# One copy of 1024 columns for a unit's eight transposed tiles, in six of eight batches of an attention block

## The chip, the cores and the metric

The kernel runs on one core of one Trainium2 chip. The metric is the device time of one execution in microseconds (us), from the profiler and from the runs' own timing. The engines are named as the profile names them: PE (matrix engine) and PEld (its weight loads), DVE (vector), ACT (scalar), POOL (general purpose) and SP (which issues the DMAs). L1985 is line 1985 of the kernel before.

## The reference, cut to what matters

Eight batches of 1024 nodes with 128 features go through two blocks. Block 1 is a graph attention. Block 2, where the change lies, is a graph convolution, an attention of four heads and a feed-forward layer:

```python
h  = relu(_layernorm((L_norm @ x) @ Wc + bc, g1, be1))
x1 = h + x
q, k, v = (x1 @ Wq), (x1 @ Wk), (x1 @ Wv)        # 4 heads of 32
scores = jnp.where(adjacency > 0, q @ k.T / sqrt(32), -1e9)
attn = softmax(scores); o = attn @ v             # 1024 x 1024 for each head
x2 = _layernorm(x1 + o @ Wo + bo, g2, be2)
out = _layernorm(x2 + gelu(x2 @ W1 + b1) @ W2 + b2, g3, be3)
```

## The kernel before, in words

Block 2 works on one batch after the other (`batches`, 0 to 7). A batch has 32 units: a unit is one tile of 128 rows of one head's attention matrix, 128 x 1024. All is in f32. The engines run programs of their own, each written out unit by unit in `body`, and meet by semaphores alone. For each unit:

- PE multiplies the scores of two units at a time (`scores_pair`, L1974) into banks 0 to 3 of the accumulator memory.
- DVE adds the mask and takes the row minimum (`low_unit`, L1795, 128x1024) and writes `prob`, which has four slots.
- ACT takes the exponential in place, with the row sum (`exp_unit`, L1645).
- PE transposes the unit's eight 128x128 tiles (`transpose_unit`, L1985): the first four, the low half, into bank 4 (`BANK_T`), the other four, the high half, into bank 5. Each half ends in a signal of its own (`tlo_ready`, `thi_ready`).
- One copy of 128x512 takes bank 4 to `pt` (`evac_lo`: L1655 on ACT, L1804 on DVE) and another one bank 5 (`evac_hi`: L1666 on ACT, L1813 on DVE). They count `ptlo_done` and `pthi_done`. There is one pair of transpose banks: the next unit's low half waits for the low copy of this unit, its high half for the high copy.
- After each eight units PE multiplies `pt` with the values (`values_piece`, L2001) in two pieces.

Which engine copies a half is a table: 19 of the 32 low halves are ACT's (`LO_BY_SCALAR`), and all high halves but 8 (`HI_BY_VECTOR`). In step u of a batch PE has, in this order, the scores of units u and u+1 (if u is even), a list of side steps (`BESIDE`), the transposes of unit u-2, a values piece if one is due, and more side steps. ACT has the exponential of unit u-1, side steps (`ASIDE`), the copies of unit u-2 and, in four steps of 32, `copy_out` (L1675). DVE has the mask of unit u (for the pairs in `PAIRED`, of u and u+1), side steps, the copies of unit u-2, and side steps. The side steps are the rest of block 2 for the batch before (`rt`, `wo`, `x2t`, `w1`, `w2`) and the batch after (`h1t`, `g`, `ag`, `x1t`, `q`, `k`, `v`). Those that matter below: `h1t0` and `h1t1` are transposes whose copies on ACT (L362) free the products `g0` and `g1` on PE (L458); `w10` to `w13` are products (L1949) whose results ACT takes with a Gelu (L1639), after a load of its table; `rden` is a reciprocal on DVE (L1761).

```python
for half, (free, ready) in enumerate(((ptlo_done, tlo_ready), (pthi_done, thi_ready))):
    if not isinstance(U, int) or U >= 1:
        pe.wait_ge(free, U * 1)
    for q in range(HT):
        ...
    ins.then_inc(ready, 1)
```

Of the kernel before, what the change touches and what calls it, by code (L numbers as in the profile page):

```python
# [9 lines left out]
ACT = mybir.ActivationFunctionType  # L10
AX = mybir.AxisListType

P = 128
B, N, D, H = 8, 1024, 128, 4
T = N // P
# [81 lines left out]
def across(vec):  # L97
# [24 lines left out]
}  # L122
BESIDE_LAST = {
# [14 lines left out]
LO_BY_SCALAR = (4, 5, 6, 7, 9, 10, 11, 13, 14, 16, 17, 18, 20, 22, 25, 28, 29, 30, 31)  # L138
HI_BY_VECTOR = (1, 10, 12, 15, 17, 23, 24, 29)
PAIRED = (0, 2, 4, 10, 12, 13)  # L140
LO_LAST = (0, 1, 2, 4, 5, 6, 7, 8, 9, 11, 13, 14, 15, 16, 17, 18, 20, 21, 22, 23, 24, 25, 26, 28, 30)
HI_LAST = (0, 3, 9, 13, 15, 17, 19, 21, 25, 29)
PAIRED_LAST = (0, 2, 4, 5, 13)
# [1117 lines left out]
def block2(nc, x1_dram, kept_dram, out, banks, shared, prep):  # L1261
    with ExitStack() as ctx:
# [82 lines left out]
        res = hid[:, 1, :].rearrange("p (t d) -> p t d", t=T)  # L1345
        def tables(bt):

            keep = lambda s: s in PREP2 or bt > 0
            pick = lambda source: {u: [[s for s in half if keep(s)] for half in source.get(u, ([], []))] for u in range(UNITS)}
            return pick(BESIDE_LAST if bt == END else BESIDE), pick(ASIDE_LAST if bt == END else ASIDE)  # L1350

        def kind_of(s):

# [31 lines left out]
        def bank_order():  # L1385

            last, before = {}, {}

            def take(name, bank, freed_by):

                if name not in before:
                    before[name] = last.get(bank)
                    last[bank] = freed_by

            def take_final(s):

                bank = FINAL_BANK[s[2:]]
                if bank < BANK_T:
                    last.setdefault(bank, (low_done, B * UNITS))
                if BANK_T <= bank < BANK_O:  # L1400
                    last.setdefault(bank, ((ptlo_done, pthi_done)[bank - BANK_T], B * UNITS))
                take(s, bank, final_freed(s))

            for bt in range(B):
                table = tables(bt)[0]
                for u in range(UNITS):
                    for half in (0, 1):
                        if half == 1:
                            found = quarters(u, AV_AT[0])
                            if found and (bt > 0 or not found[1]):  # L1410
                                q, ago = found
                                g = (bt - ago) * (T // QT) + q
                                take(("O", g), BANK_O, (oT_done, g + 1))
                            if bt == END and u == UNITS - 1:
                                take(("O", B * (T // QT) - 1), BANK_O, (e_on, len(FINAL_PIECES)))
                        for s in table[u][half]:
                            if s.startswith("f_"):
                                take_final(s)
                                continue
                            if s not in BANKED and s not in CONV:  # L1420
                                continue
                            n = bt + 1 if s in PREP2 or s in CONV else bt - 1
                            name = s[:3] + "a" if s in CONV else s
                            whole = s[:3] if s in CONV else s
                            take((name, n), number(whole), P2.freed(whole, n) if s in PREP2 else freed(whole, n))
            for s in TAIL_PE:
                if s.startswith("f_"):
                    take_final(s)
            return before
# [20 lines left out]
        def quarters(u, at):  # L1450
# [4 lines left out]
                        return q, ago  # L1455
            return None

        def low_by_scalar(n, u):

            return u in (LO_LAST if n == END else LO_BY_SCALAR)  # L1460

        def high_by_scalar(n, u):

            return u not in (HI_LAST if n == END else HI_BY_VECTOR)

        block = ctx.enter_context(nc.Block())

# [160 lines left out]
        def _(act):  # L1628
# [17 lines left out]
                                     scale=-1.0, accum_out=den[:, par, u:u + 1]).then_inc(exp_done, 1)  # L1646

            def evac_lo(bt, u):
                q, i, h = u // QU, u % QU // H, u % H
                act.wait_ge(tlo_ready, bt * UNITS + u + 1)  # L1650
                g = bt * (T // QT) + q
                if u % QU == 0 and (not isinstance(g, int) or g >= 2):

                    act.wait_ge(av_done, g - 1)
                nc.scalar.activation(pt[:, q % 2, 0:HT, h, P * i:P * (i + 1)],  # L1655
                                     banks[:, BANK_T, :].rearrange("p (t n) -> p t n", t=HT), ACT.Copy)\
                    .then_inc(ptlo_done, 1)

            def evac_hi(bt, u):
                q, i, h = u // QU, u % QU // H, u % H  # L1660
                act.wait_ge(thi_ready, bt * UNITS + u + 1)
                g = bt * (T // QT) + q
                if u % QU == 0 and (not isinstance(g, int) or g >= 2):

                    act.wait_ge(av_done, g - 1)
                nc.scalar.activation(pt[:, q % 2, HT:T, h, P * i:P * (i + 1)],  # L1666
                                     banks[:, BANK_T + 1, :].rearrange("p (t n) -> p t n", t=HT), ACT.Copy)\
                    .then_inc(pthi_done, 1)

            def copy_out(bt, q):  # L1670
# [77 lines left out]
        def _(dve):  # L1748
# [47 lines left out]
                                               ALU.add, ALU.min, ntop[:, u:u + 1]).then_inc(low_done, 1)  # L1796

            def evac_lo(bt, u):
                q, i, h = u // QU, u % QU // H, u % H
                dve.wait_ge(tlo_ready, bt * UNITS + u + 1)  # L1800
                g = bt * (T // QT) + q
                if u % QU == 0 and (not isinstance(g, int) or g >= 2):
                    dve.wait_ge(av_done, g - 1)
                nc.vector.tensor_copy(pt[:, q % 2, 0:HT, h, P * i:P * (i + 1)],  # L1804
                                      banks[:, BANK_T, :].rearrange("p (t n) -> p t n", t=HT)).then_inc(ptlo_done, 1)

            def evac_hi(bt, u):
                q, i, h = u // QU, u % QU // H, u % H
                dve.wait_ge(thi_ready, bt * UNITS + u + 1)
                g = bt * (T // QT) + q  # L1810
                if u % QU == 0 and g >= 2:
                    dve.wait_ge(av_done, g - 1)
                nc.vector.tensor_copy(pt[:, q % 2, HT:T, h, P * i:P * (i + 1)],  # L1813
                                      banks[:, BANK_T + 1, :].rearrange("p (t n) -> p t n", t=HT)).then_inc(pthi_done, 1)

            def final_stats(i, src_done):

# [65 lines left out]
            def body(bt, par, bk):  # L1883
                table = tables(bt)[1]

                def aside(half, u):
                    for s in table[u][half]:
                        if s.startswith("f_"):
                            final_step(s[2:-1], int(s[-1]))
                        else:  # L1890
                            P2.dve_step(s, bt + 1, bank_of(s)) if s in PREP2 else post_step(s, bt - 1, 1 - par)

                for u in range(UNITS):
                    paired = u // 2 in (PAIRED_LAST if bt == END else PAIRED)
                    if u % 2 == 0 or not paired:
                        low_unit(bt, u)
                    if u % 2 == 0 and paired:
                        low_unit(bt, u + 1)
                    aside(0, u)
                    if bk != 0 or u >= 2:  # L1900
                        if not low_by_scalar(*late(bt, u, 2)):
                            evac_lo(*late(bt, u, 2))
                        if not high_by_scalar(*late(bt, u, 2)):
                            evac_hi(*late(bt, u, 2))
                    aside(1, u)
# [13 lines left out]
        def _(pe):  # L1919
# [57 lines left out]
            def transpose_unit(bt, u):  # L1977
                U = bt * UNITS + u
                pe.wait_ge(exp_done, U + 1)
                for half, (free, ready) in enumerate(((ptlo_done, tlo_ready), (pthi_done, thi_ready))):  # L1980
                    if not isinstance(U, int) or U >= 1:
                        pe.wait_ge(free, U * 1)
                    for q in range(HT):
                        t = HT * half + q
                        ins = nc.tensor.transpose(banks[:, BANK_T + half, P * q:P * (q + 1)],  # L1985
                                                  prob[:, u % SLOTS, P * t:P * (t + 1)], ident[:, :])
                    ins.then_inc(ready, 1)

            def values_piece(bt, q, par, k):

                g = bt * (T // QT) + q
                if k == 0:
                    pe.wait_ge(ptlo_done, bt * UNITS + (q + 1) * QU)
                    pe.wait_ge(pthi_done, bt * UNITS + (q + 1) * QU)
                    if before["O", g] is not None:

# [10 lines left out]
            def values_tile(i):  # L2007

                q = T // QT - 1
                pe.wait_ge(ptlo_done, END * UNITS + q * QU + H * (i + 1))  # L2010
                pe.wait_ge(pthi_done, END * UNITS + q * QU + H * (i + 1))
                if i == 0:

# [115 lines left out]
```

## Time and profile before

| | |
|---|---|
| median of 3 runs | 1204.25 us (1203.71 to 1204.42) |
| the profiled execution, its own time | 1205.89 us |
| its span, first to last instruction | 1204.1 us |
| PE busy over the span | 1127.3 us (94%) |
| DVE busy | 813.0 us (68%) |
| ACT busy | 791.2 us (66%) |
| POOL busy | 535.9 us (45%) |

The rows of the trace that are used further down are times from the start of the span. A row of the timeline has its start, its length, the engine, line, operation, output and inputs, and in brackets the idle time of the engine ahead of it with what ended it; instructions of one kind in a row are merged (x8). Block 2 begins near 416 us. Its batches 1 to 6 repeat one pattern of 97.8 us each, so that a row of batch 4 (803 to 901 us) stands for the same one in the other five.

### The profile page before, as it was taken

To read this page: it belongs to the slowest core of one execution; us is meant where nothing else is said; L and a number is where in the kernel's file an instruction comes from. 1 tells how busy PE (TensorE), PEld (TensorE's weight loads), DVE (VectorE), ACT (ScalarE), POOL (GpSimd) and SP (SyncE) were. 2 spreads that over 40 slices of the span, in tenths; PEclk is the share of its full clock that TensorE was granted. 3 is DMA by queue.
4 is the path that set the end of the run, shared out by engine and by line. 5 is a ranking of instruction groups with operands and counts; after the bars stand their busy time and mean duration, and the time that the engine had idled before them with its cause. 6 is when DMAs were issued, how large, how long until landed. Compare 5 with 4: busy or idle time off the path is not lost.

```text
span 1204.1 us, 25642 instructions
## 1 busy us (share of the span) xinstructions
PE 1127.3 (94%) x10166; PEld 748.6 (62%) x10166; DVE 813.0 (68%) x1701; ACT 791.2 (66%) x1444; POOL 535.9 (45%) x835
## 2 busy tenths in 40 slices
PE   4699999999999889999999999999999999999996
PEld 3355565665566466576667668657657666766554
DVE  4876786676666557665785676675676578567686
ACT  4345545554632377877795796886787779578774
POOL 2433333343333034156437626555555643763451
PEclk9799999999999999999999999999999999999999
DMA  7001011011000300200400210130030040021010
GB/s 217 2 19 36 2 36 35 1 36 53 1 19 19 79 1 13 68 2 1 115 2 1 68 48 2 36 80 2 24 92 2 1 114 2 1 62 54 1 37 18
DMA packets 64214, 42.27 MB, mean 35 GB/s; under 512 B 2272, under 2 KB 61024, under 8 KB 64096
## 3 DMA queue, kind: packets, MB, share of 16 engines
q1 hardware_dynamic: 64096, 40.64, 12.4%
q8 instruction: 81, 1.33, 0.5%
q14 instruction: 37, 0.30, 0.1%
HBM read 21.76 MB, written 12.58 MB: 29 GB/s over the span
## 4 chain that ended last, share of the span: by engine, by line
PE 50%; ACT 9%; DVE 3%; POOL 1%; issue 1%; DMA 0%; DVEq 0%; SPq 0%
PE banks L1985 15%; PE banks L2001 9%; PE banks L1974 9%; PE banks L466 6%; ACT prob L1645 4%; PE banks L458 2%; PE banks L494 2%; PE banks L1957 2%; ACT pt L1655 1%; PE banks L451 1%; DVE prob L1795 1%; PE banks L1949 1%; PE banks L1941 1%; ACT pt L1666 1%; ACT L1639 1%
## 5 line engine op out<-in xcount | busy, mean ns | idle before, releaser
L1795 DVE CUSTOM_DVE_ANT_0 prob<-banks,off 128x1024 f32<-128x1024 f32 x256 | 306.5, 1219 | 106.2 <-PE banks L1974 105.7
L1645 ACT ACTIVATE prob<-prob,ntop 128x1024 f32<-128x1024 f32 x256 | 295.4, 1154 | 13.5 <-DVE ntop L1795 12.5
L1985 PEld LDWEIGHTS banks<-ident,prob 128*128 128x128 f32 x2048 | 226.3, 142 | 112.6 <-issue 61.3
L1985 PE MATMUL banks<-ident,prob 128*128 128x128 f32 x2048 | 274.4, 277 | 12.9 <-ACT pt L1655 10.9
L1655 ACT ACTIVATE pt<-banks 128x512 f32<-128x512 f32 x158 | 94.3, 597 | 91.4 <-PE banks L1985 90.8
L1974 PE MATMUL banks<-qk 32*128 32x512 f32 x512 | 145.6, 645 | 5.1 <-DVE ntop L1795 3.3
L780 POOL TENSOR_SCALAR z<-z 128x1024 bf16<-128x1024 bf16 x64 | 67.1, 1048 | 163.8 <-DVE z L964 163.4
L1161 PE MATMUL banks<-hT 128*128 128x512 f32 x256 | 125.7, 615 | 5.4 <-ACT prob L855 3.9
L855 ACT ACTIVATE prob<-banks,nmax 128x1024 f32<-128x1024 f32 x64 | 71.2, 1112 | 85.8 <-DVE nmax L976 85.7
L1974 PE MATMUL banks<-kswap,qswap 32*128 32x512 f32 x448 | 126.2, 640 | 0.0
L1184 PE MATMUL banks<-pt,hrow 128*128 128x512 f32 x256 | 121.4, 600 | 0.0
L2001 PE MATMUL banks<-pt,vrow 128*32 128x256 f32 x1984 | 119.9, 382 | 0.0
L1666 ACT ACTIVATE pt<-banks 128x512 f32<-128x512 f32 x190 | 113.9, 600 | 7.3 <-PE banks L1985 7.3
L964 DVE SCALAR_TENSOR_TENSOR z<-banks,off 128x1024 bf16<-128x1024 f32 x64 | 77.9, 1218 | 51.7 <-PE banks L1161 51.7
L970 DVE CUSTOM_DVE_ANT_0 banks<-banks,z 128x1024 f32<-128x1024 f32 x64 | 78.8, 1231 | 29.8 <-POOL z L780 29.8
L466 PEld LDWEIGHTS banks<-parts,adjT 128*128 128x128 fp8e4 x1536 | 87.9, 98 | 5.4 <-issue 4.9
L466 PE MATMUL banks<-parts,adjT 128*128 128x128 bf16 x1536 | 91.1, 219 | 0.0
L2001 PEld LDWEIGHTS banks<-pt,vrow 128*32 128x32 f32 x1984 | 58.1, 109 | 42.2 <-issue 10.3
L1804 DVE COPY pt<-banks 128x512 f32<-128x512 f32 x98 | 67.4, 688 | 24.0 <-PE banks L1985 23.7
L1172 PEld LDWEIGHTS banks<-ident,prob 128*128 128x128 f32 x512 | 59.4, 142 | 26.3 <-issue 22.3
L1161 PEld LDWEIGHTS banks<-hT 128*128 128x128 f32 x256 | 45.9, 194 | 46.1 <-issue 41.0
L1172 PE MATMUL banks<-ident,prob 128*128 128x128 f32 x512 | 67.6, 275 | 6.0 <-DVE pt L985 3.9
(204 smaller groups left out, 1762.4 us busy)
## 6 DMA issues: line engine op xcount, KB each, us to landing
xin<-in_x SPq DMA_DIRECT2D x8, 512.0 KB, 5.5
pt<-in_adj SPq DMA_DIRECT2D x8, 512.0 KB, 10.3
h1x<-after_block SPq DMA_DIRECT2D x8, 512.0 KB, 4.5
x_of_two_batches<-h1x SPq DMA_DIRECT2D x8, 512.0 KB, 3.2
after_block<-xn SPq DMA_DIRECT2D x7, 512.0 KB, 3.5
qswap<-qk SPq DMA_DIRECT2D x14, 256.0 KB, 3.8
hid<-x_of_two_batches SPq DMA_DIRECT2D x7, 512.0 KB, 5.2
hid<-after_block SPq DMA_DIRECT2D x7, 512.0 KB, 4.0
```

What stands on the lines that cost most here:

```text
L466: ins = nc.tensor.matmul(bank[:, P * q:P * (q + 1)], adjT[:, j, P * t:P * (t + 1)], gparts[part][:, j, :], start=(j == 0 and part == 0), s ...
L970: nc.vector.tensor_tensor_reduce(scores[u % 2], scores[u % 2], z[:, u % 2, :], 1.0, -3.0e38, ALU.add, ALU.max, top[:, u:u + 1]).then_inc(t ...
L1161: ins = nc.tensor.matmul(scores[u % 2][:, HALF * k:HALF * (k + 1)], hT[:, par, P * u:P * (u + 1)], hT[:, par, HALF * k:HALF * (k + 1)], st ...
L1172: ins = nc.tensor.transpose(banks[:, BANK_T + half, P * q:P * (q + 1)], prob[:, u % 2, P * t:P * (t + 1)], ident[:, :])
L1184: ins = nc.tensor.matmul(obank, hrow[:, par, j, :], pt[:, gpar, j, :], start=(j == 0), stop=(j == T - 1))
L1645: nc.scalar.activation(prob[:, u % SLOTS, :], prob[:, u % SLOTS, :], ACT.Exp, bias=ntop[:, u:u + 1], scale=-1.0, accum_out=den[:, par, u:u ...
L1655: nc.scalar.activation(pt[:, q % 2, 0:HT, h, P * i:P * (i + 1)], banks[:, BANK_T, :].rearrange("p (t n) -> p t n", t=HT), ACT.Copy)\
L1666: nc.scalar.activation(pt[:, q % 2, HT:T, h, P * i:P * (i + 1)], banks[:, BANK_T + 1, :].rearrange("p (t n) -> p t n", t=HT), ACT.Copy)\
L1795: nc.vector.tensor_tensor_reduce(prob[:, u % SLOTS, :], scores[u % 2], off[:, u // H, :], 1.0, 3.0e38, ALU.add, ALU.min, ntop[:, u:u + 1]) ...
L1974: ins = nc.tensor.matmul(banks[:, 2 * a + k, :], q, keys, start=True, stop=True, tile_position=(r, 0))
L1985: ins = nc.tensor.transpose(banks[:, BANK_T + half, P * q:P * (q + 1)], prob[:, u % SLOTS, P * t:P * (t + 1)], ident[:, :])
L2001: ins = nc.tensor.matmul(banks[HD * h:HD * (h + 1), BANK_O, 0:QN], vrow[:, par, j, HD * h:HD * (h + 1)], pt[:, q % 2, j, h, :], start=(j = ...
```

## The change: one copy for both transpose banks, batches 1 to 6

In batches 1 to 6 (`IN_ONE`) a unit has no low copy. Its high copy starts at bank 4 instead of bank 5, has 1024 columns, and is on the engine that had the low copy (`high_by_scalar` returns `low_by_scalar`). It waits for `thi_ready`, all eight transposes. It counts `pthi_done` only. PE's low half waits for that same count (`lower_free`), that is for the whole copy of the unit before. Batches 0 and 7 have empty lists (`IN_ONE_FIRST`, `IN_ONE_LAST`) and keep two copies; the tables `BESIDE_FIRST`, `ASIDE_FIRST`, `LO_FIRST`, `HI_FIRST` and `PAIRED_FIRST` hold for batch 0 what was picked from the common ones.

```diff
+IN_ONE = tuple(range(32))
+IN_ONE_FIRST = ()
+IN_ONE_LAST = ()
...
+        def in_one(n, u):
+
+            return u in (IN_ONE_FIRST if n == 0 else IN_ONE_LAST if n == END else IN_ONE)
+
+        def in_two(U):
+
+            return sum(not in_one(n, u) for n in range(B) for u in range(UNITS) if n * UNITS + u < U)
+
+        def lower_free(U):
+
+            return (pthi_done, U) if in_one((U - 1) // UNITS, (U - 1) % UNITS) else (ptlo_done, in_two(U))
...
         def high_by_scalar(n, u):
 
-            return u not in (HI_LAST if n == END else HI_BY_VECTOR)
+            if in_one(n, u):
+                return low_by_scalar(n, u)
+            return u not in (HI_FIRST if n == 0 else HI_LAST if n == END else HI_BY_VECTOR)
...
             def evac_lo(bt, u):
+                if in_one(bt, u):
+                    return
...
-                nc.scalar.activation(pt[:, q % 2, HT:T, h, P * i:P * (i + 1)],
-                                     banks[:, BANK_T + 1, :].rearrange("p (t n) -> p t n", t=HT), ACT.Copy)\
+                t, k = (0, BANK_T) if in_one(bt, u) else (HT, BANK_T + 1)
+                nc.scalar.activation(pt[:, q % 2, t:T, h, P * i:P * (i + 1)],
+                                     banks[:, k:BANK_T + 2, :].rearrange("p k (t n) -> p (k t) n", t=HT), ACT.Copy)\
...
                 for half, (free, ready) in enumerate(((ptlo_done, tlo_ready), (pthi_done, thi_ready))):
-                    if not isinstance(U, int) or U >= 1:
-                        pe.wait_ge(free, U * 1)
+                    if U >= 1:
+                        pe.wait_ge(*lower_free(U)) if half == 0 else pe.wait_ge(free, U)
...
-                    pe.wait_ge(ptlo_done, bt * UNITS + (q + 1) * QU)
+                    pe.wait_ge(ptlo_done, in_two(bt * UNITS + (q + 1) * QU))
```

DVE's `evac_hi` is changed as ACT's is.

## Rows read from the trace of the kernel before

**Rows 1.** Busy time in one batch: stretch, PE, PEld, DVE, ACT, POOL, clock, DMA

```profile
803.30:901.10 97.80, 95.37 (x964) 66.25 (x961) 65.14 (x130) 75.69 (x140) 54.18 (x85) 1.00 0.13 36
```

**Rows 2.** Timeline around units 28 to 31 of batch 4, 0 and 1 of batch 5

```profile
893.51 1.09 PE L1985 MATMUL banks<-ident,prob 128*128 128x128 f32 x8
...
894.58 0.59 ACT L1655 ACTIVATE pt<-banks 128x512 f32<-128x512 f32 x1
...
895.05 0.60 ACT L1666 ACTIVATE pt<-banks 128x512 f32<-128x512 f32 x1
...
895.31 1.07 PE L1985 MATMUL banks<-ident,prob 128*128 128x128 f32 x8 [0.70 <-ACT pt L1655]
...
896.41 0.69 DVE L1813 COPY pt<-banks 128x512 f32<-128x512 f32 x1 [0.39 <-PE banks L1985]
...
897.41 1.06 PE L1985 MATMUL banks<-ident,prob 128*128 128x128 f32 x8
...
899.03 1.07 PE L1985 MATMUL banks<-ident,prob 128*128 128x128 f32 x8 [0.55 <-ACT pt L1655]
...
901.13 1.07 PE L1985 MATMUL banks<-ident,prob 128*128 128x128 f32 x8
...
903.99 1.09 PE L1985 MATMUL banks<-ident,prob 128*128 128x128 f32 x8
```

**Rows 3.** All copies of a form over the whole run: count, busy us, mean ns

```profile
L1655 ACT ACTIVATE pt<-banks 128x512 f32<-128x512 f32 x158 | 94.3, 597 | 91.4 <-PE banks L1985 90.8
...
L855 ACT ACTIVATE prob<-banks,nmax 128x1024 f32<-128x1024 f32 x64 | 71.2, 1112 | 85.8 <-DVE nmax L976 85.7
...
L1675 ACT ACTIVATE oT<-banks 128x256 f32<-128x256 f32 x31 | 11.9, 384 | 34.9 <-PE banks L2001 34.9
...
L964 DVE SCALAR_TENSOR_TENSOR z<-banks,off 128x1024 bf16<-128x1024 f32 x64 | 77.9, 1218 | 51.7 <-PE banks L1161 51.7
L1804 DVE COPY pt<-banks 128x512 f32<-128x512 f32 x98 | 67.4, 688 | 24.0 <-PE banks L1985 23.7
```

**Rows 4.** Timeline of PE, batch 4: transposes of units 1 to 3, 6, 7, 22, 23

```profile
806.16 1.09 PE L1985 MATMUL banks<-ident,prob 128*128 128x128 f32 x8
...
808.25 1.09 PE L1985 MATMUL banks<-ident,prob 128*128 128x128 f32 x8
...
811.63 1.04 PE L1985 MATMUL banks<-ident,prob 128*128 128x128 f32 x8
...
821.39 1.04 PE L1985 MATMUL banks<-ident,prob 128*128 128x128 f32 x8
...
823.16 1.04 PE L1985 MATMUL banks<-ident,prob 128*128 128x128 f32 x8
...
876.82 1.04 PE L1985 MATMUL banks<-ident,prob 128*128 128x128 f32 x8
...
878.66 1.04 PE L1985 MATMUL banks<-ident,prob 128*128 128x128 f32 x8
```

**Rows 5.** Timeline of DVE, batch 4, ahead of unit 2's low copy

```profile
808.06 0.34 DVE L1761 RECIPROCAL rden<-den 128x32 f32<-128x32 f32 x1
...
809.54 1.22 DVE L1795 CUSTOM_DVE_ANT_0 prob<-banks,off 128x1024 f32<-128x1024 f32 x1
...
810.68 0.69 DVE L1804 COPY pt<-banks 128x512 f32<-128x512 f32 x1
```

**Rows 6.** Timeline, batch 4: unit 4 and h1t1's copy; unit 14 and w12

```profile
814.60 1.04 PE L1985 MATMUL banks<-ident,prob 128*128 128x128 f32 x8
...
816.21 0.60 ACT L362 ACTIVATE fT<-banks 128x512 f32<-128x512 f32 x1
...
849.25 1.09 PE L1985 MATMUL banks<-ident,prob 128*128 128x128 f32 x8
...
850.91 1.15 ACT L1645 ACTIVATE prob<-prob,ntop 128x1024 f32<-128x1024 f32 x1
...
855.82 1.98 PE L1949 MATMUL banks<-fTq,w_sb 128*128 128x512 f32 x4 [0.95 <-ACT hid L1639]
```

More of the change, by code:

```diff
@@ L122 @@
 }
+BESIDE_FIRST = {
+    5: (["h1t0"], []), 6: (["h1t1"], ["g0", "g1"]), 10: ([], ["ag0a", "ag0b", "ag0c", "ag0"]), 13: ([], ["ag1a"]),
+    15: (["ag1b", "ag1c"], ["ag1"]), 22: (["x1t0"], ["x1t1"]), 23: (["q0"], []), 24: (["k0"], ["v0"]),
+    25: ([], ["v1", "q1"]), 26: (["k1"], []),
+}
+ASIDE_FIRST = {
[4 rows of a table added]
+    26: (["k1"], ["qstack"]), 29: ([], ["kstack"]),
+}
 BESIDE_LAST = {
@@ L140 @@
 PAIRED = (0, 2, 4, 10, 12, 13)
+LO_FIRST = (4, 5, 6, 7, 9, 10, 11, 13, 14, 16, 17, 18, 20, 22, 25, 28, 29, 30, 31)
+HI_FIRST = (1, 10, 12, 15, 17, 23, 24, 29)
+IN_ONE = tuple(range(32))
+IN_ONE_FIRST = ()
+IN_ONE_LAST = ()
+PAIRED_FIRST = (0, 2, 4, 10, 12, 13)
 LO_LAST = (0, 1, 2, 4, 5, 6, 7, 8, 9, 11, 13, 14, 15, 16, 17, 18, 20, 21, 22, 23, 24, 25, 26, 28, 30)
@@ L1346, in tables @@
         def tables(bt):
-            keep = lambda s: s in PREP2 or bt > 0
-            pick = lambda source: {u: [[s for s in half if keep(s)] for half in source.get(u, ([], []))] for u in range(UNITS)}
-            return pick(BESIDE_LAST if bt == END else BESIDE), pick(ASIDE_LAST if bt == END else ASIDE)
+            pick = lambda first, steady, end: {u: (first if bt == 0 else end if bt == END else steady).get(u, ([], []))
+                                               for u in range(UNITS)}
+            return pick(BESIDE_FIRST, BESIDE, BESIDE_LAST), pick(ASIDE_FIRST, ASIDE, ASIDE_LAST)
         def kind_of(s):
@@ L1400, in take_final @@
                 if BANK_T <= bank < BANK_O:
-                    last.setdefault(bank, ((ptlo_done, pthi_done)[bank - BANK_T], B * UNITS))
+                    last.setdefault(bank, (lower_free(B * UNITS), (pthi_done, B * UNITS))[bank - BANK_T])
                 take(s, bank, final_freed(s))
@@ L1456, in quarters @@
             return None
+        def in_one(n, u):
[4 more added lines that the diff above has]
+            return (pthi_done, U) if in_one((U - 1) // UNITS, (U - 1) % UNITS) else (ptlo_done, in_two(U))
         def low_by_scalar(n, u):
-            return u in (LO_LAST if n == END else LO_BY_SCALAR)
+            return u in (LO_FIRST if n == 0 else LO_LAST if n == END else LO_BY_SCALAR)
         def high_by_scalar(n, u):
-            return u not in (HI_LAST if n == END else HI_BY_VECTOR)
+            if in_one(n, u):
+                return low_by_scalar(n, u)
+            return u not in (HI_FIRST if n == 0 else HI_LAST if n == END else HI_BY_VECTOR)
         block = ctx.enter_context(nc.Block())
@@ L1798, in evac_lo @@
             def evac_lo(bt, u):
+                if in_one(bt, u):
+                    return
                 q, i, h = u // QU, u % QU // H, u % H
@@ L1812, in evac_hi @@
                     dve.wait_ge(av_done, g - 1)
-                nc.vector.tensor_copy(pt[:, q % 2, HT:T, h, P * i:P * (i + 1)],
-                                      banks[:, BANK_T + 1, :].rearrange("p (t n) -> p t n", t=HT)).then_inc(pthi_done, 1)
+                t, k = (0, BANK_T) if in_one(bt, u) else (HT, BANK_T + 1)
+                nc.vector.tensor_copy(pt[:, q % 2, t:T, h, P * i:P * (i + 1)],
+                                      banks[:, k:BANK_T + 2, :].rearrange("p k (t n) -> p (k t) n", t=HT)).then_inc(pthi_done, 1)
             def final_stats(i, src_done):
@@ L1893, in body @@
                 for u in range(UNITS):
-                    paired = u // 2 in (PAIRED_LAST if bt == END else PAIRED)
+                    paired = u // 2 in (PAIRED_FIRST if bt == 0 else PAIRED_LAST if bt == END else PAIRED)
                     if u % 2 == 0 or not paired:
@@ L2009, in values_tile @@
                 q = T // QT - 1
-                pe.wait_ge(ptlo_done, END * UNITS + q * QU + H * (i + 1))
+                pe.wait_ge(ptlo_done, in_two(END * UNITS + q * QU + H * (i + 1)))
                 pe.wait_ge(pthi_done, END * UNITS + q * QU + H * (i + 1))
```

4 rows, old and new, of the table ASIDE_FIRST are left out of this document.

## The prediction

> **What bounds the kernel now.** I read the busy times by batch first. In one of the six batches that the change touches PE is busy for 95.37 us of 97.80, ACT for 75.69 and DVE for 65.14 [rows 1]: PE sets the pace, and 2.43 us of idle time is all that a batch has to take up delays of PE. Next the timeline of the transposes, the one place where the copies meet PE. Units 29 and 31 show it: PE sits idle for 0.70 and 0.55 us until a copy of ACT has emptied the low bank [rows 2]. So the copies hold PE up already, here through ACT, which at the end of a batch runs exponentials and copies without a break. What the reader is to see is the distance from the end of one unit's eight transposes to the start of the next unit's. It is 0.56 us for units 30 to 31 (897.41 + 1.06 = 898.47, then 899.03), 0.71 for 28 to 29, 1.03 for 29 to 30 [rows 2]. Such short distances are possible because the two banks are emptied apart: the low half of the next unit starts while the high copy of this one still runs. Last I read the forms of the copies, for the price of a longer one.
>
> **The change, part by part.** It removes 32 copies of 512 columns in each of six batches, doubles the length of the other 32, and makes two waits later. The copy waits for eight transposes instead of four, and the next unit's first transpose waits for the whole copy.
>
> *Length of a copy.* No copy of 1024 columns from the accumulator memory is in the trace. On ACT 256 columns take 384 ns and 512 take 597 [rows 3], 0.83 ns a column, which gives 1.02 us for 1024. From below it is bounded by two copies of 512 at the 0.47 us in which they follow each other (894.58 to 895.05 [rows 2]): 0.94. From above by the exponential of 1024 columns from the same memory, 1.11 [rows 3]. I take 1.02, as it comes from plain copies. A copy frees the engine for the next instruction 0.12 us before its end (0.59 - 0.47), so it holds ACT for 0.90 where the pair held it for 0.94. On DVE 512 columns take 0.69, and 1024 columns of another operation from the same memory 1.22 [rows 3]; I take 1.22, with 1.14 until the next instruction (809.54 to 810.68 [rows 5]). So a whole copy is hardly cheaper than the pair. The gain of the change is 0.04 us of ACT a unit, where PE is the bound, and I cost it at nothing.
>
> *The turnaround.* A copy that waits starts 0.03 us after the last transpose (unit 29: 895.31 + 1.07 = 896.38, DVE at 896.41), and the transposes that wait for a copy start 0.14 after its end (unit 28: 894.58 + 0.59 = 895.17, unit 29 at 895.31) [rows 2]. So from the end of one unit's transposes to the start of the next ones no less than 0.03 + 1.02 + 0.14 = 1.19 us can pass with a copy on ACT, and 0.03 + 1.22 + 0.14 = 1.39 with one on DVE. Where the distance now is shorter, PE stops for the difference. Behind its wait stand the scores of the next pair, the values piece and the side steps, so all of PE's work moves. Per batch (the engine by `LO_BY_SCALAR`):
>
> - 28 to 29, ACT: 0.71, so +0.48. 29 to 30: 1.03, +0.16. 30 to 31: 0.56, +0.63. 31 to 0: 899.03 + 1.07 to 901.13 is 1.03, +0.16 [rows 2]. Together 1.43.
> - 1 to 2, DVE: 806.16 + 1.09 to 808.25 is 1.00, +0.39 [rows 4]. A pair of scores alone lies in it, and four more links have the same 1.00: 27 to 28 on DVE, +0.39; 7 to 8, 9 to 10 and 25 to 26 on ACT, +0.19 each. Together 1.35.
> - 6 to 7, ACT: 821.39 + 1.04 to 823.16 is 0.73, +0.46. 22 to 23: 876.82 + 1.04 to 878.66 is 0.80, +0.39 [rows 4]. Together 0.85.
> - 2 to 3, DVE, by its queue. Unit 1's copy now starts at 806.16 + 1.09 + 0.03 = 807.28 and holds DVE until 808.42; the reciprocal and two masks behind it take the 2.62 us from 808.06 to 810.68 [rows 5], so unit 2's copy starts at 811.04 and ends at 812.26, and unit 3 can start at 812.40 instead of 811.63 [rows 4]. That is 0.77, of which 0.39 was counted with unit 2: +0.38.
> - `g1`, by ACT's queue: the copy of `h1t1` stands behind unit 4's copies. That copy now starts at 814.60 + 1.04 + 0.03 = 815.67 and holds ACT until 816.57; `h1t1` started at 816.21 [rows 6]. PE has nothing else ahead of `g1`: +0.36.
> - 14 to 15, ACT: unit 15 now follows closely, and PE would lose 0.85. But PE next waits 0.95 us for a Gelu ahead of `w12` [rows 6], which takes that up; what stays is ACT's own delay on the way to the Gelu. Unit 14's copy starts at 849.25 + 1.09 + 0.03 = 850.37 and holds ACT until 851.27, and the exponential behind it began at 850.91 [rows 6]: +0.36.
>
> The sum is 1.43 + 1.35 + 0.85 + 0.38 + 0.36 + 0.36 = 4.73 us a batch, 28.4 us for six. The other links cost nothing, as a values piece, a convolution or side steps lie between the transposes: the commonest distance among them is 1.79 (901.13 + 1.07 to 903.99 [rows 2]), over both turnarounds. If a side step there were not enough cover, a link would cost 0.1 or so.
>
> *Moved engines.* Eight high copies of a batch go from ACT to DVE and three the other way. DVE has 32 us free in a batch [rows 1]; except in the link 2 to 3 I cost this at nothing, and price it at up to 0.5 us in a place where a mask is late. Semaphores, the code of batches 0 and 7, DMAs, SP and POOL are not moved: nothing. PE's clock stays: a hole of 0.95 us in each batch leaves it at 1.00 [rows 1, 6], and the new ones are shorter.
>
> From the rows alone, then: 1205.89 + 28.4 = 1234.3 us for the profiled execution. That one stands 1.64 above the median of the runs shown, so I forecast 1204.25 + 28.4 = 1232.6.
>
> The trace has ACT at three quarters busy and PE idle behind its copies [rows 1, 2]. The Trainium skill, Perfetto Trace Analysis, section "Optimizing Scalar/DVE Operations", says for such a case that breaking up instructions may let work complete sooner, where the engine is not saturated but causes bubbles elsewhere. The change does the reverse; by that half of the rule the time rises, as in the sum.
>
> **The rivals.**
>
> *A, the relief of ACT decides: faster.* Around the turn of a batch PE waits for ACT, not the other way [rows 2]. From unit 27's high copy to unit 0's, ACT has nine half copies at 0.47 us, 4.23; afterwards four whole ones at 0.90, 3.60, as units 27 and 0 go to DVE. That is 0.63 us a batch, 3.8 for six: 1200.5. It decides if the banks are free again before ACT's queue lets the next transposes go. Against it: the distance of 0.56 us from unit 30 to 31 can't hold a copy of even 0.94. The same section of the Trainium skill says that grouping into larger operations can improve throughput if the engine is saturated; that is this rival, and ACT has that for some ten units of 32 only.
>
> *B, the delays are taken up: slower by less.* PE's 2.43 us of idle time a batch [rows 1] could all swallow delay, where I let it do so once. Then 4.73 - 2.43 = 2.30 a batch, 13.8 for six: 1218. Against it: most of that idle time is itself a wait for a copy (0.70 and 0.55), which is inside the distances counted.
>
> *C, nothing in it:* the transposes of a unit could start late for other reasons (the exponential) in all links. Then 1204. The brackets that name a copy [rows 2] speak against it.
>
> **How the numbers follow.** Forecast 0.82, a still dearer turnaround 0.03, B 0.08, A 0.05, C 0.02. The unknowns: ACT's copy between 0.94 and 1.11 moves eleven terms by -0.08 to +0.09, which is -5.3 to +5.9 us for six batches. The three terms by queues (1.10 a batch, 6.6 in all) may be taken up; the hand-over of 0.17 rests on two rows, and 0.05 more of it on twelve links is 3.6. So the range is 1232.6 - 11.9 to 1232.6 + 9.5: 1221 to 1242. A measurement here tells about 0.2%, 2.4 us, from no change. Faster 0.05 (A), same 0.02 (C), slower 0.93.
>
> **What would show it.** In batches 1 to 6: 19 copies of 128x1024 on ACT near 1.02 us and 13 on DVE near 1.22; the batch near 102.5 us long with PE's busy time still near 95; waits of PE's transposes for the copies in some ten units, the distances 28 to 29 up to 31 to 0 all near 1.19; 1 to 2 and 27 to 28 near 1.39; batches 0 and 7 as before. A batch under 99 us would make the forecast wrong, and distances under 1.1 would say that the whole copy is not what PE waits for.

## The result

| | before | after |
|---|---|---|
| median of 3 runs | 1204.25 us | 1233.12 us (1231.74 to 1234.04) |
| ratio to before, 95% interval | | 1.0237 (1.0217 to 1.0257) |
| profiled execution, its span | 1205.89, 1204.1 us | 1231.74, 1229.9 us |
| one of batches 1 to 6 | 97.83 us | 102.57 us |

The kernel is 28.9 us slower by the medians; 28.4 were forecast. A batch is measured from unit 1's transposes to the next batch's: 806.16 to 903.99 before [rows 2, 4], 817.91 to 920.48 in the rows below. Six times 4.74 us is 28.4. The spans of the two profiled executions differ by 25.8 only, since unit 0 of batch 0 starts at 416.85 us in the one after and at 419.27 in the one before: block 1, which is unchanged, was 2.4 us shorter in that execution. Its length differs from one execution to the next (416.93, 418.50 and 419.67 in three of the kernels below), and the batches hardly do: each of the six is 102.57 us within 0.02.

The page of the kernel after, its head and engines (compare the table of before), and the busy times of one batch [rows 1]:

```profile
span 1229.9 us, 25426 instructions
...
PE 1131.7 (92%) x10166; PEld 747.8 (61%) x10166; DVE 825.2 (67%) x1653; ACT 775.6 (63%) x1300; POOL 536.2 (44%) x835
```

```profile
815.10:917.60 102.50, 96.19 (x960) 66.18 (x961) 67.16 (x122) 73.02 (x116) 54.23 (x85) 1.00 0.13 35
```

PE's work hardly changed (95.37 to 96.19 us busy) while the batch grew by 4.7: PE now has 6.3 us of idle time in a batch where it had 2.4. ACT is relieved by 2.7 us a batch and DVE has 2.0 more; neither shows in the time of a batch. The granted clock stays at 1.00, the upper of its two levels (2.4 GHz).

What PE waits for in that batch of the kernel after (who waits, for whom, us, times, longest), and the new copies by form:

```profile
PE banks L2023 <- ACT pt L1701: 3.7, 5, 1.2
PE banks L2023 <- DVE pt L1851: 0.7, 2, 0.3
PE banks L1987 <- ACT hid L1671: 0.6, 1, 0.6
PE banks L476 <- ACT fT L380: 0.4, 1, 0.4
```

```profile
L1701 ACT ACTIVATE pt<-banks 128x1024 f32<-128x1024 f32 x114 | 116.4, 1021 | 105.9 <-PE banks L2023 102.3
L1851 DVE COPY pt<-banks 128x1024 f32<-128x1024 f32 x78 | 95.4, 1224 | 31.5 <-PE banks L2023 31.5
```

The copies cost what was forecast, 1.021 us on ACT and 1.224 on DVE (1.02 and 1.22). The waits of the transposes (L2023, L1985 before) for copies are what has grown: two of them with 1.25 us before (0.70 + 0.55 [rows 2]), seven with 4.4 us (3.7 + 0.7) after.

The timeline of the kernel after, at the turn from batch 4 to batch 5, from unit 27's copy to unit 1 of batch 5, answers to [rows 2]:

```profile
907.17 1.23 DVE L1851 COPY pt<-banks 128x1024 f32<-128x1024 f32 x1 [0.52 <-PE banks L2023]
...
908.54 1.06 PE L2023 MATMUL banks<-ident,prob 128*128 128x128 f32 x8 [0.34 <-DVE pt L1851]
...
909.64 1.02 ACT L1701 ACTIVATE pt<-banks 128x1024 f32<-128x1024 f32 x1 [0.83 <-PE banks L2023]
910.56 1.14 ACT L1677 ACTIVATE prob<-prob,ntop 128x1024 f32<-128x1024 f32 x1
...
910.81 1.06 PE L2023 MATMUL banks<-ident,prob 128*128 128x128 f32 x8 [1.21 <-ACT pt L1701]
...
911.91 1.02 ACT L1701 ACTIVATE pt<-banks 128x1024 f32<-128x1024 f32 x1
...
913.08 1.07 PE L2023 MATMUL banks<-ident,prob 128*128 128x128 f32 x8
...
914.18 1.02 ACT L1701 ACTIVATE pt<-banks 128x1024 f32<-128x1024 f32 x1
...
915.35 1.06 PE L2023 MATMUL banks<-ident,prob 128*128 128x128 f32 x8 [1.21 <-ACT pt L1701]
...
917.62 1.07 PE L2023 MATMUL banks<-ident,prob 128*128 128x128 f32 x8
...
920.48 1.09 PE L2023 MATMUL banks<-ident,prob 128*128 128x128 f32 x8
```

Read it as a chain that goes back and forth: transposes end at 909.60, the copy starts at 909.64, ends at 910.66, the next transposes start at 910.81, and so on, four times with 2.27 us each. The distance from one unit's transposes to the next is 1.21 in all four links, where it was 0.71, 1.03, 0.56 and 1.03 [rows 2]. ACT, which bounded this stretch before, now waits for PE: 0.83 us ahead of the first of these copies, and about 0.1 us ahead of each of the next three. It is a close second there, as one copy and one exponential take 2.16 of the 2.27 us (909.64 to 911.80).

All links of a batch that moved by 0.1 us or more, from the rows of the transposes as in that example. "Later" is how much further apart the starts of the two units' transposes are:

| link | engine of the copy | distance before | after | later | forecast |
|---|---|---|---|---|---|
| 28 to 29, 29 to 30 | ACT | 0.71, 1.03 | 1.21, 1.21 | 0.47, 0.17 | 0.48, 0.16 |
| 30 to 31, 31 to 0 | ACT | 0.56, 1.03 | 1.21, 1.21 | 0.66, 0.17 | 0.63, 0.16 |
| 1 to 2, 27 to 28 | DVE | 1.00, 1.00 | 1.41, 1.41 | 0.41, 0.41 | 0.39, 0.39 |
| 7 to 8, 9 to 10, 25 to 26 | ACT | 1.00 each | 1.21 each | 0.23, 0.20, 0.20 | 0.19 each |
| 6 to 7, 22 to 23 | ACT | 0.73, 0.80 | 1.21, 1.21 | 0.48, 0.40 | 0.46, 0.39 |
| 2 to 3 | DVE | 2.29 | 2.57 | 0.25 | 0.38 |
| 4 to 5 (`g1`) | ACT | 2.72 | 3.09 | 0.37 | 0.36 |
| 14 to 15, then 15 to 16 | ACT, DVE | 0.34, 5.90 | 1.21, 5.41 | 0.87, -0.49 | together 0.36 |

These make 4.80; the other links differ by 0.08 or less and take 0.06 off.

### The profile page after: what moved, and what is told of

Same layout as the page of the kernel before. It is cut to its first block, busy times and chain, and to the rows that moved or that the text cites. A ratio compares the mean times of both kernels' runs of the same rounds, so it can differ in the third digit from the quotient of the medians.

```text
span 1229.9 us, 25426 instructions
## 1 busy us (share of the span) xinstructions
PE 1131.7 (92%) x10166; PEld 747.8 (61%) x10166; DVE 825.2 (67%) x1653; ACT 775.6 (63%) x1300; POOL 536.2 (44%) x835
## 4 chain that ended last, share of the span: by engine, by line
PE 51%; ACT 8%; DVE 4%; issue 2%; POOL 1%; DMA 0%; DVEq 0%; SPq 0%; ACTq 0%
PE banks L2023 18%; PE banks L2039 9%; PE banks L2012 8%; PE banks L484 6%; ACT pt L1701 3%; PE banks L512 2%; ACT prob L1677 2%; PE banks L1995 2%; PE banks L469 2%; PE banks L476 1%; DVE pt L1851 1%; PE banks L1987 1%; ACT L1671 1%; DVE prob L1830 1%; PE banks L1979 1%
## 5 line engine op out<-in xcount | busy, mean ns | idle before, releaser
L2023 PEld LDWEIGHTS banks<-ident,prob 128*128 128x128 f32 x2048 | 224.7, 141 | 142.2 <-issue 102.1
L2023 PE MATMUL banks<-ident,prob 128*128 128x128 f32 x2048 | 274.1, 277 | 36.4 <-ACT pt L1701 22.3
L1701 ACT ACTIVATE pt<-banks 128x1024 f32<-128x1024 f32 (+1 forms) x160 | 144.0, 900 | 110.5 <-PE banks L2023 106.9
L1851 DVE COPY pt<-banks 128x1024 f32<-128x1024 f32 (+1 forms) x96 | 107.8, 1123 | 36.2 <-PE banks L2023 36.0
L884 ACT ACTIVATE pt<-banks 128x512 f32<-128x512 f32 x64 | 38.1, 596 | 46.9 <-PE banks L1190 46.8
```

Source lines behind the costliest of these rows:

```text
L1701: nc.scalar.activation(pt[:, q % 2, t:T, h, P * i:P * (i + 1)], banks[:, k:BANK_T + 2, :].rearrange("p k (t n) -> p (k t) n", t=HT), ACT.C ...
L1851: nc.vector.tensor_copy(pt[:, q % 2, t:T, h, P * i:P * (i + 1)], banks[:, k:BANK_T + 2, :].rearrange("p k (t n) -> p (k t) n", t=HT)).then ...
```

## The experiments

My theory: the time goes into the turnaround of the single pair of banks. Copy and transposes can no longer overlap, and where the next unit's transposes came sooner than the turnaround allows, PE stops. Rival 1: the longer copies and their move between the engines cost by themselves, about evenly over the units. Rival 2: PE's later wait alone is the loss, whenever the copy starts.

**Far and near links.** The new kernel with one copy in some units only; in the others two copies as before.

```diff
-IN_ONE = tuple(range(32))
+IN_ONE = (0, 3, 5, 8, 10, 11, 12, 13, 15, 16, 17, 18, 19, 21, 23, 24, 26)
```

> One copy only in the 17 units after which the next unit's transposes come 1.4 us or more later in the kernel before (0, 3, 5, 8, 10 to 13, 15 to 19, 21, 23, 24, 26 of batches 1 to 6); the other 15 keep two. My theory (the loss is the turnaround of the one pair of banks, in the links that are too short for it): 1204 to 1206 us, as before; at most unit 0's longer copy on DVE delays a mask and costs 0.2 us a batch. Rival 1 (the longer copies and their move between the engines cost by themselves, about evenly): 28.9 x 17/32 = 15 us more, 1219.

Measured: 1207.61 us against 1204.37 of before, ratio 1.0027 (1.0017 to 1.0037); a batch is 98.20 us.

```diff
-IN_ONE = tuple(range(32))
+IN_ONE = (1, 2, 4, 6, 7, 9, 14, 20, 22, 25, 27, 28, 29, 30, 31)
```

> One copy only in the other 15 units (1, 2, 4, 6, 7, 9, 14, 20, 22, 25, 27 to 31 of batches 1 to 6). My theory: all of the loss, 1231 to 1234 us. Rival 1 (evenly over the units): 28.9 x 15/32 = 13.5 more, 1218.

Measured: 1232.82 us, ratio 1.0235 (1.0220 to 1.0251); a batch is 102.56 us. So 15 units have all of the loss and 17 nearly none of it. Rival 1 falls: copies of the same length cost nothing in one place and 0.66 us in another. The far units' small loss is above the 1204 to 1206 expected. By the batches it is 0.37 us each, 2.2 in all, where 0.2 a batch was allowed for; 0.36 of it lies in one link, 2 to 3. The timeline of the kernel with the 17 far units, ahead of unit 3 of batch 4:

```profile
806.30 1.22 DVE L1830 CUSTOM_DVE_ANT_0 prob<-banks,off 128x1024 f32<-128x1024 f32 x1
...
807.56 1.15 ACT L1677 ACTIVATE prob<-prob,ntop 128x1024 f32<-128x1024 f32 x1 [1.03 <-DVE ntop L1830]
...
808.70 3.17 ACT L375 ACTIVATE h1x<-h1x,nmr_ln,rstd_ln 128x128 f32<-128x128 f32 x8
...
812.02 0.63 PE L469 MATMUL banks<-ident,h1x 128*128 128x128 f32 x4 [0.32 <-ACT h1x L375]
```

Unit 0's longer copy on DVE makes the mask of unit 3 late, ACT waits 1.03 us for it, eight small activations (L375) stand behind that on ACT, and PE waits 0.32 us for the last of them. To try that reading, unit 0 went back to two copies:

```diff
-IN_ONE = (0, 3, 5, 8, 10, 11, 12, 13, 15, 16, 17, 18, 19, 21, 23, 24, 26)
+IN_ONE = (3, 5, 8, 10, 11, 12, 13, 15, 16, 17, 18, 19, 21, 23, 24, 26)
```

> One copy in 16 units of batches 1 to 6 (the 17 far ones without unit 0). My theory, with unit 0's copy on DVE as the cause of the 0.36 us a batch that the 17 cost: 1204.3 us, no difference, batch 97.83 us. Rival 1 (the copies' length by itself): 1206 or more.

Measured: 1205.15 us against 1204.52, ratio 1.0004 (0.9996 to 1.0013); a batch is 97.84 us, and no link differs by more than 0.01 from before. Sixteen units with one copy are free, and bring nothing.

**One wait at a time.** The kernel before, two copies; only the waits are moved, in batches 1 to 6.

```diff
                     if not isinstance(U, int) or U >= 1:
                         pe.wait_ge(free, U * 1)
+                    if half == 0 and UNITS < U <= END * UNITS:
+                        pe.wait_ge(pthi_done, U)
```

> The kernel before with two copies, but in batches 1 to 6 a unit's first transpose waits for both copies of the unit before. My theory, by the timeline of before: a link gets the high copy's end + 0.14 us: 28 to 29 +0.48, 30 to 31 +0.29 on top, 27 to 28 +0.20, 7 to 8 +0.15, 6 to 7 +0.09, 22 to 23 +0.07, 1 to 2 +0.03, and 14 to 15 is taken up by the Gelu: 1.3 us a batch, 8 in all, 1212 us. Rival 2 (PE's later wait alone is the whole loss): 1230 to 1234. Rival 1: 1204.

Measured: 1210.82 us, ratio 1.0050 (1.0035 to 1.0065); a batch is 98.77 us, 0.94 more. Rival 2 falls. The 1.3 forecast was too much, mainly since it counted the 0.18 of link 27 to 28 again in link 28 to 29, which moved by 0.30 and not 0.48; another 0.09 is in link 7 to 8 (0.06 for 0.15).

```diff
-                act.wait_ge(tlo_ready, bt * UNITS + u + 1)
+                act.wait_ge(thi_ready if 0 < bt < END else tlo_ready, bt * UNITS + u + 1)
...
-                dve.wait_ge(tlo_ready, bt * UNITS + u + 1)
+                dve.wait_ge(thi_ready if 0 < bt < END else tlo_ready, bt * UNITS + u + 1)
```

> The kernel before with two copies and its early wait of PE, but in batches 1 to 6 the low copy starts only after all eight transposes. My theory: the turnaround becomes 0.03 + 0.60 + 0.14 = 0.77 us on ACT, which costs 30 to 31 +0.21, 28 to 29 +0.06, 6 to 7 +0.04, and 0.43 or less each by the queues at g1, at the Gelu and at link 2 to 3 (+0.31): 1.5 us a batch, 9 in all, 1213 us. Rival 2 (PE's later wait alone): 1204. Rival 1: 1204.

Measured: 1215.22 us, ratio 1.0091 (1.0074 to 1.0108); a batch is 99.69 us, 1.86 more. The turnaround of a low copy on ACT is 0.78 us in the links 6 to 7, 28 to 29 and 30 to 31 (0.77 expected). The 1.5 expected was 0.36 too little. Link 23 to 24, which the estimate had left out, has 0.38: there PE waits for an ACT copy of the `v` product that stands behind unit 22's copies. Link 2 to 3 has 0.19 of the 0.31 expected.

Both edits together:

> Two copies on their engines of before, but with both waits of the change: the low copy starts after all eight transposes, and the next unit's first transpose waits for both copies (batches 1 to 6). My theory: the turnaround is the product of the two waits together, not of the copy's length; ACT's pair takes 0.03 + 0.47 + 0.60 + 0.14 = 1.24 us, 0.04 more than the one copy, while the pairs on two engines (27, 29) take about 0.9: some 4.9 us a batch, 1230 to 1236 us. If the two waits only added up (0.94 and 1.86 us a batch by the distances in the two runs that had one of them): 2.8 a batch, 1221. Rival 1 (length and engine of the copies): 1204.

Measured: 1233.93 us, ratio 1.0240 (1.0227 to 1.0254); a batch is 102.65 us, 4.82 more, against 4.74 with one copy and 2.80 for the two edits added. Units 28 and 29 in the timeline of this kernel (there the transposes are L1987):

```profile
910.85 1.07 PE L1987 MATMUL banks<-ident,prob 128*128 128x128 f32 x8
...
911.96 0.60 ACT L1655 ACTIVATE pt<-banks 128x512 f32<-128x512 f32 x1
...
912.45 0.59 ACT L1666 ACTIVATE pt<-banks 128x512 f32<-128x512 f32 x1
...
913.18 1.06 PE L1987 MATMUL banks<-ident,prob 128*128 128x128 f32 x8 [1.27 <-ACT pt L1666]
```

Two copies of 512 behind a late start and ahead of a late release make a distance of 1.27 us; one of 1024 makes 1.21. So that the 1024 columns go in one instruction is not the cause; the two waits are, and together they cost more than their sum: each alone leaves the other half's overlap, and most distances of 1.00 have room for one of them but not for both. Behind unit 27, whose pair is on two engines, the distance is 1.19 where about 0.9 was expected; the run with the late wait alone has the same 1.19.

**Relief of ACT alone**, a part of rival A of the prediction without the longer turnaround: the kernel before, one high copy moved from ACT to DVE, in batches 0 to 6.

```diff
-HI_BY_VECTOR = (1, 10, 12, 15, 17, 23, 24, 29)
+HI_BY_VECTOR = (1, 10, 12, 15, 17, 23, 24, 27, 29)
```

> The kernel before, two copies and all its waits, with one high copy (unit 27, batches 0 to 6) moved from ACT to DVE, where DVE is idle. It tries rival A's mechanism alone, relief of ACT with no longer turnaround. By the timeline of before the exponential of unit 29 starts 0.48 us earlier, the low copy of unit 28 0.37 earlier, and that stays to the next batch: 0.37 us in each of seven batches, 2.6 in all, 1201.7 us. If ACT's queue sets nothing there: 1204.3.

Measured: 1202.33 us against 1204.52, ratio 0.9985 (0.9976 to 0.9994); a batch is 97.61 us, 0.22 less in each of the batches 1 to 6. Batch 0 takes 89.59 us, where the other kernels have 90.23 to 90.63. It is the one version here that beats both kernels, by 0.15%. Why 0.22 and not 0.37: the timeline of this kernel, units 28 and 29 of the batch that ends near 898 us:

```profile
890.56 1.09 PE L1985 MATMUL banks<-ident,prob 128*128 128x128 f32 x8
...
891.84 1.22 DVE L1795 CUSTOM_DVE_ANT_0 prob<-banks,off 128x1024 f32<-128x1024 f32 x1
...
891.99 1.07 PE L1985 MATMUL banks<-ident,prob 128*128 128x128 f32 x8 [0.34 <-ACT pt L1655]
...
893.22 0.70 PE L1974 MATMUL banks<-qk 32*128 32x512 f32 x2 [0.16 <-DVE ntop L1795]
```

Unit 29's transposes do come 0.37 us sooner (distance 0.34 instead of 0.71), but the next scores then wait 0.16 us for the mask of unit 31, which DVE started at 891.84, and link 29 to 30 gives 0.19 back. The same happens once more: link 30 to 31 is 0.18 shorter and 31 to 0 is 0.10 longer. One wait took the place of another.

## Why the prediction was right, and where not

**What bounds the kernel**: PE, with ACT at the turn of a batch. The near and far runs, the rows of the turn and the run with ACT relieved bear both out.

**The price of a copy**: 1.021 and 1.224 us against 1.02 and 1.22 taken. Of the three prices in the prediction, the line through the 256 and 512 column copies was the right one. The Trainium skill, ScalarE: Activation LUTs, section "What ACT_TABLE_LOAD costs", gives 186 ns + 0.833 ns a column for an activation with immediate scale and bias, an estimate of 1039 ns for 1024 columns; the measured 1021 decides.

**The turnaround**: 1.21 measured and 1.19 taken on ACT, 1.41 and 1.39 on DVE; the hand-over to PE after the copy is 0.15 us and the one ahead of it 0.04. With the table above, eleven links are within 0.04 us of their term. The profile names waits for a copy in seven units, where some ten were expected.

**The terms by queues**: `g1` (0.37 for 0.36) and the Gelu (0.38 net for 0.36) held; there, as forecast, PE loses 0.87 at unit 15 and gets 0.49 back: 0.35 ahead of `w12`, where its wait shrinks from 0.95 [rows 6] to 0.60, and 0.14 ahead of the scores behind unit 15. The step that missed is the term of the link 2 to 3, "+0.38": it measured 0.25. The prediction took the 2.62 us of the reciprocal and two masks [rows 5] as work of DVE's queue. In the kernel after, the same three take 2.49 (820.18 to 822.67):

```profile
819.04 1.23 DVE L1851 COPY pt<-banks 128x1024 f32<-128x1024 f32 x1 [0.52 <-PE banks L2023]
820.18 0.34 DVE L1796 RECIPROCAL rden<-den 128x32 f32<-128x32 f32 x1
820.44 1.16 DVE L1830 CUSTOM_DVE_ANT_0 prob<-banks,off 128x1024 f32<-128x1024 f32 x1
...
821.53 1.22 DVE L1830 CUSTOM_DVE_ANT_0 prob<-banks,off 128x1024 f32<-128x1024 f32 x1
...
822.67 1.22 DVE L1851 COPY pt<-banks 128x1024 f32<-128x1024 f32 x1
...
824.04 1.07 PE L2023 MATMUL banks<-ident,prob 128*128 128x128 f32 x8
```

The first mask follows the reciprocal after 0.26 us instead of 0.33 and itself holds DVE for 1.09 instead of 1.15. The earlier figures held a wait for the scores. In the kernel before, the scores end at 808.32, and the mask that reads them starts 0.07 us later:

```profile
807.73 0.59 PE L1974 MATMUL banks<-kswap,qswap 32*128 32x512 f32 x2
...
808.39 1.23 DVE L1795 CUSTOM_DVE_ANT_0 prob<-banks,off 128x1024 f32<-128x1024 f32 x1
```

The stretch from the reciprocal to the copy is 2.62 us there, where the scores end 0.26 after the reciprocal's start, and 2.54 in the kernel with the 17 far units, where they end 0.17 after it. Where they end ahead of it, it is 2.50 (by 0.17, the kernel with the late start, whose copies have 512 columns) and 2.49 (by 0.11, the kernel after). So about 0.13 us of the delay was swallowed by a wait that the stretch held.

Ten of the eleven plain links were priced 0.01 to 0.04 too low, by the hand-overs: they make 3.80 for 3.63. The link 2 to 3 (0.13) and the links without a term (0.06) took as much off. That the sum came out at 4.74 for 4.73 is luck to that extent.

**The clock**: the prediction held it at 1.00 since the new holes of PE would be shorter than 0.95 us. Two of them are 1.21 in the rows above, and the granted clock of that batch is 1.00 all the same; the premise was wrong, the conclusion held.

**Moved engines**: costed at nothing, and 16 of 17 far units bear that out; unit 0's copy alone would cost 0.36 us a batch by a late mask (the prediction allowed up to 0.5 in such a place). In the full change it stays hidden, as unit 3 is later there anyway: with the 15 near units alone, where unit 0 has two copies, link 2 to 3 has the same 0.25.

**The rivals**: A, of which one moved copy was tried, is a true mechanism of 0.22 us a batch where nothing lengthens the turnaround; in this change ACT waits for PE in the links of the turn, so it has no room. B, that PE's idle time takes the delays up, holds at the Gelu only. C falls. The Trainium skill, Perfetto Trace Analysis, section "Optimizing Scalar/DVE Operations", says that breaking up instructions may let work complete sooner where an engine that isn't saturated causes bubbles elsewhere. The trace agrees: with the larger copies, 3.7 us a batch of PE's waits are for ACT's copies, where there were 1.25 before. The run with both waits late adds that smaller instructions by themselves bring nothing (4.82 us lost against 4.74); the early signals do. Larger copies brought nothing in the 16 far units either (1.0004).

## What to carry to other kernels

A copy that empties a single-buffered bank sits in a loop with the work that fills it: price its merging by the turnaround (hand-over, copy, hand-over) against the distance now left between the fillings, link by link, and not by the busy time that it saves. Half-sized copies with a signal each are a form of double buffering; a late release and a late start each look cheap alone, 0.94 and 1.86 us a batch here, and cost 4.8 together. Before a fixed queue delay is added to a stretch of another queue, look whether that stretch holds a wait that the delay will swallow.

## What the runs showed of the hardware

A plain copy of 1024 columns across two banks runs at the rate of the shorter ones, with nothing lost or gained at the bank's border: 384, 597 and 1021 ns for 256, 512 and 1024 columns on ACT. From one execution to another the unchanged first block differs by up to 2.8 us (batch 0 of block 2 starts between 416.85 and 419.67 us), while the batches 1 to 6 of block 2 repeat to 0.03 us in each kernel: for a difference of a few us, compare the batches and not the spans.
